# Register loads of places and bins: range checks at the load, or a table clamped once

**Profile.** One profiled execution on the slowest core, in us unless ns is written; L12 is line 12 of the kernel. 1 busy time (PEld: TensorE's weight loads), 2 busy tenths in 40 slices (PEclk: granted clock), 3 DMA queues, 4 the chain that ended last, 5 costly groups with the idle time before them and its releaser, 6 DMA issues. The chain is left out here.

```text
span 4230.1 us, 75279 instructions
## 1 busy us (share of the span) xinstructions
PE 3192.0 (75%) x15479; PEld 2041.2 (48%) x15480; DVE 2910.1 (69%) x7447; ACT 1789.3 (42%) x4360; POOL 1743.6 (41%) x1766
## 2 busy tenths in 40 slices
PE   3788888588888747777677775877776676697997
PEld 2444444344444526544445443754454444497444
DVE  5677776777777463788878887288878877633446
ACT  1677776577777422333333321333333331233322
POOL 2777774677777001544444430254444442000000
PEclk8899999799999978899998996899989998798999
DMA  4566664376666102554545430354445452002672
GB/s 134 183 217 215 211 207 148 103 224 216 215 210 209 57 24 93 158 142 131 146 128 142 134 106 13 120 148 136 139 135 141 135 140 77 25 19 57 156 171 66
DMA packets 272624, 574.27 MB, mean 136 GB/s; under 512 B 116449, under 2 KB 156054, under 8 KB 272406
## 3 DMA queue, kind: packets, MB, share of 16 engines
q0 software_dynamic: 119808, 385.20, 31.4%
q1 hardware_dynamic: 149088, 183.77, 14.2%
q10 hardware_dynamic: 3510, 3.20, 0.2%
HBM read 450.45 MB, written 121.58 MB: 135 GB/s over the span
## 5 line engine op out<-in xcount | busy, mean ns | idle before, releaser
L1472 POOL DMA_INDIRECT rows<-dram_kv,src_idx x832 | 788.5, 948 | 1010.3 <-PE bank L1536 630.7
L674 POOL DMA_INDIRECT rows<-dram_x_parts,src_idx x832 | 871.2, 1047 | 324.1 <-issue 235.3
L697 PE MATMUL bank<-src_onehot_a,dst_onehot_a 128*128 128x512 fp8e4 (+1 forms) x3640 | 806.6, 357 | 32.0 <-DVE acc L811 31.9
L1493 PE MATMUL bank<-queries,node_edge 128*128 x1664 | 574.6, 433 | 179.7 <-ACT node_edge L1583 166.6
L1536 PE MATMUL bank<-rows,edge_node 128*128 128x264 f32 x1664 | 622.7, 461 | 93.9 <-DVE acc L1741 90.8
L811 DVE TENSOR_TENSOR acc<-bank,acc 128x257 f32 (+1 forms) x832 | 348.7, 419 | 236.9 <-PE bank L716 189.9
L1493 PEld LDWEIGHTS bank<-queries,node_edge 128*128 128x128 f32 x1664 | 337.6, 214 | 282.9 <-issue 225.5
L697 PEld LDWEIGHTS bank<-src_onehot_a,dst_onehot_a 128*128 128x128 bf16 x3640 | 325.0, 98 | 296.5 <-issue 62.3
L1583 ACT COPY node_edge<-bank 128x512 f32<-128x512 f32 x208 | 121.9, 586 | 673.3 <-PE bank L1483 673.3
L1536 PEld LDWEIGHTS bank<-rows,edge_node 128*128 128x128 f32 x1664 | 296.6, 210 | 187.6 <-DVE acc L1741 123.0
L792 DVE TENSOR_SCALAR src_onehot_a<-node_halves,slot_half,slot_one 128x1600 uint16<-128x1600 uint16 x520 | 372.7, 718 | 0.0
(11 more groups left out here) (290 smaller groups left out, 4773.1 us busy)
## 6 DMA issues: line engine op xcount, KB each, us to landing
dram_edge_counts<-row_counts SPq DMA_DIRECT2D x104, 800.0 KB
acc<-dram_edge_counts SPq DMA_DIRECT2D x50, 800.0 KB
rows<-dram_x_parts,src_idx POOLq DMA_INDIRECT x832
rows<-dram_kv,src_idx POOLq DMA_INDIRECT x832
dram_kv<-kv_out SPq DMA_DIRECT2D x50, 260.0 KB, 2.0
masks<-dram_segment_masks SPq DMA_DIRECT2D x104, 96.2 KB
dram_x_parts<-rows SPq DMA_DIRECT2D x5, 960.0 KB, 4.0
dram_x_parts<-x_parts SPq DMA_DIRECT2D x25, 192.0 KB, 1.8
```

The source lines that it names most:

```text
L674: pool.indirect_dma_start(t.rows[:, slot, j, 0:3 * width // 2], None, table, bass.IndirectOffsetOnAxis(t.src_i[:, k:k + 1], 0)).then_inc(g ...
L697: mm = pe.matmul(counts(c), dst_onehot[:, ring, n, :], src_onehot[:, ring, n, :].bitcast(F8)[:, edges(c)], start=c in ON_DVE and n == 0, s ...
L1472: pool.indirect_dma_start(t.rows[:, slot, j, :], None, d.kv, bass.IndirectOffsetOnAxis(t.src_i[:, k:k + 1], 0)).then_inc(gathered[slot], 16)
L1493: pe.matmul(t.ps[1 + j // 2 % 2][:, j % 2 * D:(j % 2 + 1) * D], onehot_t[:, j // HG, j % HG, :], t.q[:, bass.ds(bin_ * D, D)], start=True, ...
```

**Timings so far.**

| | us |
|---|---|
| time, median of 3 (4233.93 to 4239.81) | 4237.37 |
| time of the profiled execution | 4231.85 |
| its span | 4230.1 |
| TensorE (matmul) busy | 3192.0 |
| VectorE busy | 2910.1 |
| ScalarE busy | 1789.3 |
| GpSimd busy | 1743.6 |

**Task.**

```python
msgs = entity_emb[src_idx]                                                  # layers 0 and 1
agg = jax.ops.segment_sum(msgs, dst_idx, num_segments=num_triangles)
...
e = jnp.sum(q[dst] * k[src], axis=-1) / np.sqrt(DK).astype(np.float32)      # layer 2, twice
m = jax.ops.segment_max(e, dst, num_segments=n)
a = jnp.exp(e - m[dst])
z = jax.ops.segment_sum(a, dst, num_segments=n)
alpha = a / (z[dst] + 1e-09)
msg = v[src] * alpha[:, :, None]
agg = jax.ops.segment_sum(msg, dst, num_segments=n).reshape(n, H * DV)
```

**Patch.** A clamped copy of the bins' row, `bin_row`, is made once, and both tables are made from it. `places` then tells the load to leave its range check out; the callers stay as they are.

```diff
+        bin_row = sb("bin_row", [1, K])
...
-            dve.tensor_copy(t.bins[:, :], bin_f[0:1, :])
-            dve.tensor_scalar(t.acc_at[:, :], bin_f[0:1, :], float(W), None, ALU.mult)
+            done(dve.tensor_scalar(bin_row[:, :], bin_f[0:1, :], 0.0, float(NB - 1), ALU.max, ALU.min))
+            dve.tensor_copy(t.bins[:, :], bin_row[:, :])
+            dve.tensor_scalar(t.acc_at[:, :], bin_row[:, :], float(W), None, ALU.mult)
...
 def places(nc, engine, table, k, count, top):
 
-    return nc.values_load_multi_w_load_instructions(table[0:1, bass.ds(k, count)], engines=[engine],
-                                                    min_val=0, max_val=top)[1]
+    return nc.values_load_multi_w_load_instructions(
+        table[0:1, bass.ds(k, count)], engines=[engine], min_val=0, max_val=top,
+        skip_runtime_bounds_check_because="the table was clamped to this range when it was made")[1]
```

**Effect.**

| | before | after |
|---|---|---|
| time, median, us | 4237.17 (4233.93 to 4239.81, 4 runs) | 3962.08 (3957.04 to 3969.08, 4 runs) |
| span of the profiled execution, us | 4230.1 | 3955.3 |
| instructions in the profile | 75279 | 70288 |

The account below looks back on a forecast made before the run. The prediction took VectorE to be near the end of every cycle in attention and aggregation. It summed 4237 - 110 (attention) - 70 (aggregation) + 1 (clamp) = 4058 us and predicted 4060 us, between 3940 and 4175 us.

Parts of the forecast that it names:

- The check as half to two thirds of a load of four (1.6 us): VectorE in attention: the range check was estimated at half to two thirds of the 1.6 us around a load of four.
- the rival that the checks cost almost nothing: Sequencers spend almost nothing on checks beside the loads; time stays at 4235 us; within 0.2% given a chance of 0.07.
- the load left over hides behind the computing instruction ahead of it: VectorE in attention: most of what is left of a load without its check hides behind the product.
- Attention, 110 us expected: Attention: 120 to 170 us back from VectorE's loads, less where TensorE sets the pace, say 110 us.
- the uncut estimate: Attention: 120 to 170 us back on VectorE, before the allowance for TensorE setting the pace where its clock is low.
- Aggregation, 70 us expected: Aggregations: part of 189.9 us idle before L811 is the loads; some 70 us back, TensorE and GpSimd leaving little room.
- The way to a slower time, a lower TensorE clock: Second attention: denser loops bring TensorE's granted clock from 0.94 to 0.84; about 4300 us; slower given a chance of 0.03.
- The clamp, 1 us: While the tables are made: one added 1x416 clamp, under 1 us, counted as 1 us in the sum.

**Why the prediction was right in direction and short in size.**

The main cause of the 275 us is the sequencer time of the checks: two instructions per loaded value, 2496 values. On VectorE a load of four cost about 1.2 us for its checks against 0.35 us for the load itself, and the next computing instruction did not start before they were done: 0.92 us idle in one case, 213 us over both attention layers ahead of the two operations that follow the loads, 5 us after. With only VectorE's checks in attention left out, the kernel took 4087.7 us against 4233.75 us, 146 us less; with those of the aggregations left out as well, 4043.19 us; with TensorE's too, 3962.08 us. The Trainium skill (Advanced Engine Details and Errata, Sequencer and Instruction Queues) says that further engine instructions can be read and queued while the sequencer works on a control instruction; the trace does not show that for these register operations, since in attention the operation that stood behind a load and its checks started only after the last of them, all 208 times (counted in its trace).

TensorE's granted clock rose as well, from 0.92 and 0.93 in the two attention layers to 0.98 and 0.96, and what that gave was not separated by a run. It is not the main cause: VectorE's idle time ahead of its product, where it needs TensorE's queries, stayed at 107 to 108 us, while the 208 us ahead of the two operations behind its loads went.

- **The check as half to two thirds of a load of four (1.6 us): a little low.** It was about 1.2 of 1.6 us, so the rival that the checks cost almost nothing fell. That the load left over hides behind the computing instruction ahead of it was right: the idle time behind the loads, ahead of the message (values times weights) and the rescaling, fell from 213.2 to 5.4 us.
- **Attention, 110 us expected: the term that was mis-sized; it gave 220 us.** The prediction took 120 to 170 us for VectorE's idle time and cut this to 110 because TensorE would set the pace in places, and TensorE's own checks got no price. VectorE's checks alone gave 146 us, inside the uncut estimate, so the cut was wrong. TensorE's checks gave about 80 us more, but only once VectorE's were gone; left out alone they gave 11 us (ratio 0.9971, 0.9961 to 0.9981). VectorE waits once per batch for a small result of TensorE: 5 us in all before, 49 us with VectorE's checks gone and TensorE's still there, 5 us with both gone. So VectorE's delay covered most of TensorE's while both had checks. The sign stood in the trace of before: 179.7 us of idle time ahead of TensorE's queries, just where it loads the bins, put down to a copy on ScalarE. It fell to 7.0 us with TensorE's checks left out alone.
- **Aggregation, 70 us expected: somewhat high.** The idle time ahead of the additions did fall by 69.7 us, from 236.9 to 167.2 us. But the aggregations got 49.4 us shorter, and the loads there were worth 44.5 us by themselves, because GpSimd's gathers set the pace next: before, GpSimd waited 41.8 us for TensorE to free buffers, and after, for no other engine. That wait is near what was won, and it could have been read beforehand. A kernel with narrower comparisons on VectorE, whose gathers took 53.6 us less in all, was 53 us faster.
- **The way to a slower time, a lower TensorE clock: did not come.** The granted clock in the second attention was 0.96 after and 0.93 before (0.94 in the stretch that the prediction read). With only TensorE's checks left out it did fall, to 0.88, and the kernel was still 11 us faster. The price of this rival, about 4300 us, does not follow from its rows either: a tenth of 355 us per 500 us is some 115 us over the 1622 us of both attention layers, less than the 180 us that the loads were to give, so about 4170 us.
- **The clamp, 1 us: too small to see,** as was expected.

The forecast came out 98 us short of the gain (177 against 275): attention was put 110 us too low and the aggregations 21 us too high, so that the two errors in part made up for each other.

**What to carry to other kernels.**

Price a register load in a loop by its sequencer instructions, not by its bytes: here the load of four values cost 0.35 us and its range checks 1.2 us, so clamping a table once was worth 6.5% of the kernel. Idle time that always stands where an engine loads registers may belong to those loads, even when the trace puts it down to another engine: here 179.7 us put down to a copy went with the checks. When two engines wait for each other, price the removal on both: one alone gave 146 us or 11 us in attention, both together 220 us. And read how long the next engine waits today: 41.8 us of GpSimd's waiting stood against the 44.5 to 49.4 us that the aggregations gave.

**What the runs showed of the hardware that was not expected.**

GpSimd's gathers get longer beside VectorE's one-hot comparisons on 16-bit integers. In the kernel after, 255 of the 832 gathers of the aggregations took over 1.05 us, and 254 of them overlapped such a comparison (the other one stood beside VectorE's clearing of memory ahead of the loop); of the 558 that took 0.96 us or less, 36% did (counted in its trace). With four of five comparisons halved in width, which leaves the neighbour counts incomplete, the mean fell from 1065 to 1001 ns, and the kernel by 53 us. The Trainium skill (SBUF — State Buffer, Who interferes with whom) states that VectorE and GpSimd share one pair of SBUF ports, which some of VectorE's operations, among them `tensor_scalar` in its two-port modes, hold for the whole instruction. The trace agrees in that 254 of the 255 longer gathers stand beside a `tensor_scalar`; which mode it ran in, no run here shows.

The end of the loop, which turns once per four batches, costs VectorE some 3 us in attention: the longest such idle time ahead of its product was 3.4 us before and is 3.4 us after, where 22 stops take 71.3 us in all. With only TensorE's checks left out, most of the stops were 2.4 us. The time was put down to TensorE before and to issue after; its cause was not tried.
